# Factorization machine on one core: two x and weight buffers instead of four, and a last chunk split eight to four

### What is the reference?

```python
B, VOCAB, F = 1024, 50000, 64          # x is int32, zeros and ones
xv = xf @ V                            # xf = x as float32
sum_sq = jnp.sum(xv * xv, axis=-1)
sq_sum = xf @ jnp.sum(V * V, axis=-1)
second_order = 0.5 * (sum_sq - sq_sum)
linear = g_bias + xf @ bias
y = linear + second_order[:, None]     # 1024 x 1
```

### What was edited?

The kernel has two buffers of x and two of the weights. V of chunk c + 1 is split after the checks of chunk c, and the first V load carries one chunk and the tail instead of two and the tail. TensorE's loop body holds two chunks and runs 16 times. The last chunk arrives as eight tiles and then four. TensorE no longer waits for VectorE's check ahead of a step; ahead of its fifth step it waits on a semaphore that ScalarE raises by 31 at the start, and once more when the last four tiles have arrived. In the tail, VectorE checks half of the second piece besides the third, ScalarE squares the other half, and the flags of ScalarE's sums are made by VectorE instead of GpSimd.

```diff
@@ -23,9 +23,9 @@
 GROUP = 12
 CHUNK = 2
 SUBS = GROUP // CHUNK
-SLOTS = 4
-W_SLOTS = 4
-AHEAD = 2
+SLOTS = 2
+W_SLOTS = 2
+AHEAD = 1
 
 V_GROUP = 2
 V_SLOTS = 2
@@ -43,8 +43,8 @@
 X_WORDS = GROUP * BATCH
 V_WORDS = GROUP * VB
 
-PART_SUBS = SUBS // 2
-PART_WORDS = X_WORDS // 2
+PART_SUBS = 4
+PART_WORDS = PART_SUBS * CHUNK * BATCH
 
 
 
@@ -65,8 +65,9 @@
 HALF_PIECE = [2, 5]
 G_ROW = 96
 
-SQUARED = [0, 1, 3, 4, 5]
-CHECKED = 2
+SQUARED = [(0, 0, LEAD * BATCH), (1, MID * BANK // 2, MID * BANK // 2), (3, 0, MID // 2 * BANK),
+           (4, 0, MID // 2 * BANK), (5, 0, BANK)]
+CHECKED = [(1, 0, MID * BANK // 2), (2, 0, BANK)]
 assert HALVES == 2 and MID == 4
 
 
@@ -131,6 +132,8 @@
 
         x_landed = [sem(f"x_landed{s}") for s in range(SLOTS)]
         last_part_landed = sem("last_part_landed")
+
+        second_part_in = sem("second_part_in")
         v_landed = [sem(f"v_landed{s}") for s in range(V_SLOTS)]
         piece_landed = [sem(f"piece_landed{i}") for i in range(len(PIECES))]
         v_first_landed = sem("v_first_landed")
@@ -253,23 +256,23 @@
                     src = x_end[lo // BANK, :, :]
                 pool.dma_start(piece_bf(i), src).then_inc(piece_landed[i], 16)
 
-            pool.wait_ge(piece_squared, len(SQUARED))
-            nc.gpsimd.tensor_scalar(row_wide[:, 1:], square_sums[:, :], SQUARE_256, None, ALU.is_ge).then_inc(sums_flagged, 1)
-
         @block.scalar
         def _(act):
-            def sum_squares(i, of):
-                rows, n = PIECES[of][2], PIECES[of][1] * PIECES[of][4]
+            def sum_squares(i, of, first, n):
+                rows = PIECES[of][2]
                 act.wait_ge(piece_landed[of], 16)
                 if i:
                     act.wait_ge(piece_squared, i)
-                nc.scalar.activation(squares_off[0:rows, 0:n], piece_bf(of), ACT.Square,
+                nc.scalar.activation(squares_off[0:rows, 0:n], piece_bf(of)[:, first:first + n], ACT.Square,
                                      accum_out=square_sums[0:rows, i:i + 1]).then_inc(piece_squared, 1)
 
             act.wait_ge(constants_set, CONSTANTS)
-            nc.scalar.activation(act_warm[:, :], ones[:, :], ACT.Square)
-            for i, of in enumerate(SQUARED):
-                sum_squares(i, of)
+            nc.scalar.activation(act_warm[:, :], ones[:, :], ACT.Square).then_inc(second_part_in, CHUNKS - 1)
+            act.wait_ge(last_part_landed, 16)
+            act.wait_ge(second_part_in, CHUNKS - 1)
+            nc.scalar.activation(act_warm[:, :], ones[:, :], ACT.Square).then_inc(second_part_in, 1)
+            for i, (of, first, n) in enumerate(SQUARED):
+                sum_squares(i, of, first, n)
 
             act.wait_ge(flag_ready, 1)
             wide = act.value_load(wide_count[0:1, 0:1], min_val=0, max_val=P)
@@ -384,18 +387,24 @@
             dve.wait_ge(x_checked, ALL_SUBS + 1)
             fold(BATCH, 1)
             fold(BANK, 2)
-            dve.wait_ge(piece_landed[CHECKED], 16)
-            narrow(piece_bf(CHECKED), LAST_ROWS).then_inc(top_step, 1)
-            dve.wait_ge(top_step, 3)
+            steps = 2
+            for of, first, n in CHECKED:
+                dve.wait_ge(piece_landed[of], 16)
+                for at in range(first, first + n, BANK):
+                    narrow(piece_bf(of)[:, at:at + BANK], PIECES[of][2]).then_inc(top_step, 1)
+                    steps += 1
+                    dve.wait_ge(top_step, steps)
             nc.vector.tensor_reduce(top_of_row[:, :], top_bits[:, 0:BANK], AX_X, ALU.max).then_inc(top_step, 1)
             sum_parts(0)
             sum_parts(1)
-            dve.wait_ge(top_step, 4)
+            dve.wait_ge(top_step, steps + 1)
             nc.vector.tensor_scalar(row_wide[:, 0:1], top_of_row[:, :], float(BF16_256), None,
                                     ALU.is_ge).then_inc(top_flagged, 1)
             finish_y(0)
             sum_parts(2)
             sum_parts(3)
+            dve.wait_ge(piece_squared, len(SQUARED))
+            nc.vector.tensor_scalar(row_wide[:, 1:], square_sums[:, :], SQUARE_256, None, ALU.is_ge).then_inc(sums_flagged, 1)
             finish_y(1)
             dve.wait_ge(wide_counted, 1)
             nc.vector.tensor_reduce(wide_count[:, :], count_ps[0:1, 0:len(SQUARED) + 1], AX_X, ALU.max).then_inc(flag_ready, 1)
@@ -449,8 +458,7 @@
                     pe.wait_ge(x_landed[s], (body + 1) * 16)
                     for k in range(SUBS):
                         if k == PART_SUBS:
-
-                            pe.wait_ge(x_checked, (body * SLOTS + s) * SUBS + k + 2)
+                            pe.wait_ge(second_part_in, body * SLOTS + s + 1)
                         for j in range(CHUNK):
                             mm = multiply_tile(x_sub(s, k)[:, j * BATCH:(j + 1) * BATCH], w_bf[s][:, k * CHUNK + j, :], range(COLS))
                         mm.then_inc(step_summed, 1)
```

### What did one profiled run look like?

The page is one execution under the profiler, slowest core; times in us unless marked ns, Lnnn a source line. Parts: engine busy times, 40 slices in busy tenths (PEclk is TensorE's granted clock), DMA queues, the critical chain, the costliest instruction groups (busy, mean ns, idle before and its releaser), DMA issues.

```text
span 514.2 us, 7577 instructions
## 1 busy us (share of the span) xinstructions
PE 334.1 (65%) x3133; PEld 314.6 (61%) x3133; DVE 419.8 (82%) x584; ACT 8.5 (2%) x12; POOL 23.0 (4%) x44
## 2 busy tenths in 40 slices
PE   1268757577665668756577664677656578665687
PEld 0258746467664657746467664677655567565686
DVE  8989878789787888878799787888878798788876
ACT  1000000000000000000000000000000000000005
POOL 1000000000000000000000000000000000030000
PEclk9997878888787887878888787888787887797899
DMA  9999999999999999999999999999999999999994
GB/s 242 231 252 214 220 239 227 234 216 243 219 231 233 217 252 224 220 240 224 238 214 228 232 234 228 218 235 225 238 228 217 256 218 226 236 213 214 209 211 90
DMA packets 7974, 115.49 MB, mean 225 GB/s; under 512 B 1024, under 2 KB 1184, under 8 KB 3744
## 3 DMA queue, kind: packets, MB, share of 16 engines
q0 software_dynamic: 5520, 102.40, 92.9%
q1 hardware_dynamic: 2448, 13.02, 6.5%
HBM read 217.81 MB, written 0.00 MB: 424 GB/s over the span
## 4 chain that ended last, share of the span: by engine, by line
PE 56%; another core or an unknown queue 26%; DMA 16%; DVE 1%; issue 1%; POOL 0%; POOLq 0%
PE acc L439 56%; DMA x_all<-x_main 16%; DVE xv L374 0%; DVE top_bits L321 0%; DVE y_sb L382 0%; DVE xv L380 0%; POOL x_all L242 0%; POOL x_all L244 0%; DVE row_wide L394 0%; DVE wide_count L401 0%; POOLq L545 0%
## 5 line engine op out<-in xcount | busy, mean ns | idle before, releaser
L439 PE MATMUL acc<-w_bf,x_all 128*128 128x198 bf16 x3072 | 327.3, 278 | 166.4 <-DMA x_all<-x_main 163.5
L439 PEld LDWEIGHTS acc<-w_bf,x_all 128*128 128x128 bf16 x3072 | 309.3, 110 | 185.1 <-issue 128.6
L321 DVE TENSOR_TENSOR top_bits<-top_bits,x_all 128x2048 uint16<-128x2048 uint16 x192 | 235.2, 1225 | 84.2 <-DMA x_all<-x_main 78.5
L242 POOL DMA_DIRECT2D x_all<-x_main x31 | 18.3, 594 | 418.5 <-PE acc L439 417.7
L297 DVE TENSOR_REDUCE v_sum<-v_sq 128x12 f32<-128x768 f32 (+1 forms) x33 | 30.9, 935 | 0.0
L304 DVE TENSOR_TENSOR w_bf<-v_rest,w_bf 128x768 bf16<-128x768 f32 x32 | 30.7, 959 | 0.0
L295 DVE TENSOR_TENSOR v_rest<-v_in,w_bf 128x768 f32<-128x768 f32 x30 | 28.5, 951 | 0.0
L293 DVE TENSOR_TENSOR v_sq<-v_in 128x768 f32<-128x768 f32 x30 | 28.5, 950 | 0.0
L299 DVE CAST w_bf<-v_rest 128x768 bf16<-128x768 f32 x32 | 17.8, 555 | 0.0
L292 DVE CAST w_bf<-v_in 128x768 bf16<-128x768 f32 x30 | 16.6, 553 | 0.0
L266 ACT ACTIVATE squares_off<-x_tail 128x2048 bf16<-128x2048 bf16 (+2 forms) x5 | 6.6, 1313 | 493.0 <-DMA x_tail<-x_lead 492.3
(11 more groups left out here) (43 smaller groups left out, 24.5 us busy)
## 6 DMA issues: line engine op xcount, KB each, us to landing
x_all<-x_main POOLq DMA_DIRECT2D x31, 3072.0 KB, 51.2
v_in<-v_groups SPq DMA_DIRECT2D x15, 780.0 KB, 20.1
x_all<-x_main POOLq DMA_DIRECT2D x2, 1536.0 KB, 42.6
v_first<-v_start SPq DMA_DIRECT2D x1, 1007.5 KB, 4.9
x_tail<-x_lead POOLq DMA_DIRECT2D x1, 512.0 KB, 47.8
x_tail<-x_mid POOLq DMA_DIRECT2D x1, 512.0 KB, 49.7
x_tail<-x_mid POOLq DMA_DIRECT2D x2, 256.0 KB, 50.7
x_tail<-x_end POOLq DMA_DIRECT2D x2, 80.0 KB, 50.3
```

The costliest lines, as they stand in the source:

```text
L242: pool.dma_start(x_bf[s][:, :], x_main[c, :, :]).then_inc(x_landed[s], 16)
L321: nc.vector.tensor_tensor(top_bits[:, :], top_bits[:, :], x_sub(s % SLOTS, k).bitcast(U16), ALU.max).then_inc(x_checked, 1)
L439: mm = nc.tensor.matmul(block_of(q), x[:, n * P:(n + 1) * P], w, start=False, stop=False, skip_group_check=True)
```

### How long did it take before?

| | |
|---|---|
| time, median of 3 | 515.88 us (515.83 to 515.92) |
| profiled execution, its own time | 516.04 us |
| its span in the trace | 514.2 us |
| VectorE busy | 419.8 us (82%) |
| TensorE busy | 334.1 us (65%) |
| ScalarE, GpSimd busy | 8.5 us, 23.0 us |
| x queue, share of the 16 DMA engines' span | 92.9% |
| V queue, the same | 6.5% |
| granted TensorE clock, mean | 0.849 |

### What happened to the run time?

Slower: a run takes 2.5% more time than it did.

The changed kernel takes 529.72 us (median of six, 525.41 to 534.22) against 515.90 us before: ratio 1.0246, interval 1.0213 to 1.0278. It is slower by 13.8 us. The profiled execution is the slowest of the six, 534.22 us with a span of 532.4 us; the ratio leaves it out as a slow one (the medians alone give 1.027), and its losses are somewhat larger than those of the median.

The account below looks back on a forecast made before the run. Transfers of x were taken to bound the kernel up to its last 14 us. The middle keeps its pace, the end saves 1.2 us and the flags cost 0.2, so -1.0 us gives 514.9 us, range 514.0 to 518.5.

Parts of the forecast that it names:

- The step that failed: Middle of the run: with about 3.4 us to be issued and start, each x load is queued in time; no loss.
- The way to the other side: At 30 chunks, slow load starts or early-finishing DMA engines run queues dry: 0.15 us each, 519.4 us; slower 0.22.
- The end: Last chunk: eight tiles first let TensorE end 1.2 us earlier, near 509.1; flags cost VectorE 0.2 us; sum -1.0 us.

### Why was the prediction wrong?

**The main cause.** The forecast was 514.9 us, a little faster than before; the kernel took 529.72 us, 13.8 us longer than before. The changed kernel issues each load of x only 3.1 to 9.5 us before the chunk in flight has landed, and that is too late for half of them. The kernel before, with all of its buffers, and only the issue moved to that time, took 529.76 us against 515.96; the whole change took 529.72 us. With two buffers, but half of each load issued three steps earlier, the kernel took 518.55 us. So neither the count of buffers nor the weights are the main cause.

**The step that failed: that a load issued with 3.4 us of room is queued before the DMA engines run dry, so that the middle keeps its pace.** The forecast read the least room correctly: TensorE's last multiplication of a chunk ended 3.39 us before the next landing, and after the change loads had 3.1 us at least. A load was even started within that: in all but one of the loads with little room, its first slow packet started 1.2 to 2.0 us after the issue. But the stream didn't go on without loss. Loads issued 3.1 to 4.7 us ahead of the landing had 4 to 17 of their 128 packets at over 2.2 us, where 1.83 us is usual, and landed 17.2 us after their predecessor on average. Loads with 5.4 us or more had at most two such packets, and landed after 14.7 us. Part of that difference is the V load, which falls into the intervals of the late ones and alone made them 16.2 us before the change; the rest is the loss. Why the first packets of such a load take longer, no run here shows. The Trainium skill, in "DMA: Bandwidth & Descriptors", section "Latency and other measured facts", gives about 1 us to the first byte for loads issued from GpSimd. The trace comes near that in the middle of the run, with 1.2 us at the least, but the kernel's very first load took 3.8 us, from its issue at 1.24 us to its first packet at 5.0 us.

**What was left out of that step: whose landing the room is measured to.** A landing is that of the slowest of 16 DMA engines. In the kernel before the first was 1.5 us ahead of it, and in the changed one 1.2 to 3.1 us. Of rooms of 3.1 to 3.4 us, 0.4 to 2.2 us were left for the engine that was done first. In the last 4 us ahead of a landing that left the next load little room, the rate was 180 GB/s on average, where the kernel before kept 232. This is the likely reason, but no run tests it, and the size of the loss doesn't follow it load by load: the load that left 0.4 us landed 16.4 us after its predecessor, and one that left 2.1 us landed 18.3 us after.

**The way to the other side was named, but priced and weighed too low.** The forecast told of two ways to a loss: a start that takes longer than 3.4 us, or DMA engines that are done well ahead of the last and run dry at each chunk. It priced them at 0.15 us a chunk, 519.4 us in all, and gave slower a chance of 0.22. The first isn't seen; the second comes near what the runs show, but in the profiled execution only 6 of the 18.2 us are idle time of the DMA engines, and 12 are packets that take longer. The size is about 0.4 us a chunk: 13.8 us, less the 1.2 us that the end added in the profile, over 29 loads. It falls on every second chunk, the one whose load is issued in the shorter of the two alternating intervals.

**The end: right in itself, and undone by a part that the forecast overlooked.** It put the eight and four tiles and the moved checks at 1.0 us saved. With four buffers of x and of the weights, and all else of the change, the kernel took 514.68 us against 515.96, 1.3 us saved; the first eight tiles landed at 495.3 us and TensorE ended at 509.18, where the forecast had 495.2 and 509.1. But with V one chunk ahead, VectorE has to check chunk 30 for 7.5 us and then split for 5.4 us before the last chunk can be multiplied. With four buffers of x and only that added, the kernel took 518.63 us, 3.9 us more, of which 2.2 us are seen in TensorE's later end (511.37 against 509.18); where the rest goes stays open. In the changed kernel TensorE waited 1.73 us for those weights, and the stretch from the last landing to the end grew by 1.2 us instead of shrinking. This step could have been read before: a split that starts 7.5 us after chunk 30 has landed ends 13 us after it, and the first eight tiles of chunk 31 land in under 10.

**What didn't mislead.** The new wait on ScalarE and the moved flags cost nothing that shows: the kernel that kept them and took the buffers back was the fastest of all, at 514.68 us.

### What carries over to other kernels?

Where transfers set the pace, count how long before the landing of the load in flight the next one is issued, and bear in mind that the first DMA engine is done earlier, here by 1.2 to 3.1 us. A first packet 1.2 us after the issue didn't make 3.4 us enough: here loads with 3.1 to 4.8 us of room lost time on average, and loads with 5.4 us or more did not. Two buffers hide a transfer behind the work, and here they still cost time in the stream, since a buffer came free only near the end of the transfer in flight; the Trainium skill's "Trainium Kernel Development and Optimization", section "Best Practices", advises to double-buffer for performance, and here two buffers in place of four took 2.5% longer. If memory is short, loads in halves, each issued as its half comes free, gave back 11.2 of the 13.8 us with the same two buffers.

### What was unexpected of the hardware?

- Late issue hardly shows in the DMA digits. The DMA share of every slice but the last stayed at 90% or more, while the x queue's packets took 489.8 us per engine instead of 477.7 for the same bytes, and idle time grew by 6 us, from 0.6% to 1.7% of the span. A strip of nines doesn't show that the queues are kept full.
- In the changed kernel the 14.7 us intervals stayed at 14.7 us, and only those in which a V load is also carried grew, from 16.2 to 17.4 us on average, since the load that lands in them is the one issued in the short interval before. V isn't needed for it: with late issue alone, two loads without V took 15.4 and 15.5 us instead of 14.5.
- The kernels with late issue were uneven: 525.41 to 534.22 us in six executions of the changed one and 528.36 to 535.58 us in four of the kernel before with its loads issued late, against 514.54 to 515.58 us in ten of the kernel with four buffers and the new end.
